# Residual of a two-layer cross-attention made row-major by VectorE's 32x32 squares and a DRAM scratch

**Trace summary.** One profiled execution on the slowest core, in us unless ns is written; L12 is line 12 of the kernel. 1 busy time (PEld: TensorE's weight loads), 2 busy tenths in 40 slices (PEclk: granted clock), 3 DMA queues, 4 the chain that ended last, 5 costly groups with the idle time before them and its releaser, 6 DMA issues.

```text
span 478.6 us, 7462 instructions
## 1 busy us (share of the span) xinstructions
PE 461.3 (96%) x2468; PEld 389.6 (81%) x2468; DVE 343.7 (72%) x493; ACT 237.1 (50%) x385; POOL 276.1 (58%) x261
## 2 busy tenths in 40 slices
PE   8999998999999999999999999999999999999990
PEld 7788886888887888788888888788887888889780
DVE  4985678659774877559774797549784697667977
ACT  6664346533467226732467225743366234747532
POOL 1231074532768555883568556693468637649576
PEclk9999999999999999999999999999999999999996
DMA  8999052200041201310040300510031200010013
GB/s 261 342 306 230 6 131 55 80 0 2 11 123 45 67 0 45 132 47 0 0 131 22 88 0 15 160 44 0 1 105 49 66 1 0 27 62 2 1 45 131
DMA packets 36764, 33.92 MB, mean 71 GB/s; under 512 B 22656, under 2 KB 23424, under 8 KB 36736
## 3 DMA queue, kind: packets, MB, share of 16 engines
q1 hardware_dynamic: 36736, 33.57, 23.2%
HBM read 20.46 MB, written 12.58 MB: 69 GB/s over the span
## 4 chain that ended last, share of the span: by engine, by line
PE 80%; DVE 9%; issue 4%; ACT 4%; POOL 3%; DVEq 0%; ACTq 0%; POOLq 0%
PE acc L373 26%; PE out_ps L373 25%; PE sc_ps L373 13%; PE pT_ps L501 3%; PE acc L409 3%; PE pT_ps L524 2%; DVE pT_s L1050 2%; ACT pT_s L780 1%; PE acc L456 1%; PE acc L455 1%; PE acc L685 1%; DVE mx L1027 1%; POOL xf L1366 1%; POOL s L1361 1%; POOL r L1298 1%
## 5 line engine op out<-in xcount | busy, mean ns | idle before, releaser
L373 PE MATMUL acc<-x_s,w_s 128*128 128x512 f32 x384 | 95.3, 397 | 0.0
L1294 POOL TENSOR_TENSOR s<-s,rden 128x1024 f32<-128x1024 f32 x28 | 58.2, 2078 | 61.4 <-DVE rden L1045 60.7
L373 PE MATMUL out_ps<-wo_s,act_s 128*128 128x512 f32 x360 | 92.1, 401 | 0.5 <-DVE act_s L979 0.4
L373 PEld LDWEIGHTS acc<-x_s,w_s 128*128 128x128 f32 x384 | 70.5, 188 | 14.5
L373 PEld LDWEIGHTS out_ps<-wo_s,act_s 128*128 128x128 f32 x360 | 65.4, 188 | 14.6 <-issue 0.6
L1298 POOL TENSOR_TENSOR r<-r,bcast 128x512 f32<-128x512 f32 x28 | 37.0, 1336 | 41.4 <-ACT r L790 41.4
L774 ACT ACTIVATE s<-s 128x1024 f32<-128x1024 f32 x28 | 29.7, 1062 | 46.8 <-DVE s L1034 46.8
L1050 DVE TENSOR_TENSOR pT_s<-pT_ps,pT_s 128x1024 fp32r<-128x1024 f32 x28 | 33.8, 1206 | 21.7 <-ACT pT_s L780 21.7
L373 PEld LDWEIGHTS sc_ps<-k_bd,q_s 128*128 128x128 f32 x360 | 47.0, 189 | 2.7 <-DVE q_s L979 0.3
L1321 POOL TENSOR_TENSOR r<-r,bcast 128x512 f32<-128x512 f32 x28 | 36.5, 1305 | 21.9 <-ACT r L794 20.8
L373 PE MATMUL sc_ps<-k_bd,q_s 128*128 128x256 f32 x360 | 48.0, 283 | 0.0
(11 more groups left out here) (179 smaller groups left out, 790.4 us busy)
## 6 DMA issues: line engine op xcount, KB each, us to landing
out<-r SPq DMA_DIRECT2D x28, 256.0 KB, 2.0
xf<-xT SPq DMA_DIRECT2D x6, 1024.0 KB, 5.5
xf<-xT SPq DMA_DIRECT2D x8, 256.0 KB, 5.0
cw_b<-cw_scr SPq DMA_DIRECT2D x6, 256.0 KB, 3.8
hf<-w SPq DMA_DIRECT2D x4, 256.0 KB, 4.6
hf<-wkT SPq DMA_DIRECT2D x4, 256.0 KB, 5.9
r<-w SPq DMA_DIRECT2D x1, 1024.0 KB, 7.6
s<-wqT SPq DMA_DIRECT2D x1, 1024.0 KB, 10.4
```

What stands on the lines that cost most here:

```text
L373: mm = pe.matmul(out_ap, stat(a, k), mov(b, k), start=first and k == ks[0] and j == 0, stop=last and k == ks[-1] and j == 2)
L1294: pool.tensor_tensor(p, p, rden[:, t, :].unsqueeze(2).to_broadcast((P, HEADS, KEYS)), ALU.mult).then_inc(p_norm, PART)
```

**Timings so far.**

- time, median of 3: 482.04 us (481.82 to 486.36)
- the profiled execution: 480.42 us, span 478.6 us
- TensorE matmul, busy: 461.3 us (96%)
- VectorE, busy: 343.7 us (72%)
- GpSimd, busy: 276.1 us (58%)
- ScalarE, busy: 237.1 us (50%)
- TensorE in 210 to 265 us: 54.77 of 55.00 us, granted clock 1.00
- chain that ended last: TensorE 80%, VectorE 9%, ScalarE 4%, GpSimd 3%
- DMA: 33.92 MB, mean 71 GB/s

**Reference program.**

```python
# layer 0: hidden_states = x (4, 1024, 512), target = ctx_1024 (4, 64, 512)
scores = einsum('bsd,btd->bst', x, ctx)
ti     = einsum('bst,btd->bsd', softmax(scores), ctx)
h      = tanh(concat([x, ti]) @ trans_W + trans_b) + x
# layer 1: 16 heads of 32 features, 64 keys
Q = h @ Wq.T + bq;  K = ctx @ Wk.T + bk;  V = ctx @ Wv.T + bv
a   = softmax(Q K^T / sqrt(32)) V            # by head
y   = h + (a @ Wo.T + bo)
out = (y - mean(y)) * rsqrt(var(y) + 1e-5) * gamma + beta
```

**Change tried.** The residual is no longer turned by TensorE. Once `h` has been split for the queries, ScalarE adds `bo` to it in place, feature-major. VectorE transposes each chunk in squares of 32x32 into `h_turn`. SyncE writes `h_turn` to a DRAM scratch in four transfers whose access patterns put the squares in their places, and reads it back as row-major tiles into `r` (for the last block into `xf`). The features are regrouped on the host in the weights and in x so that each transfer writes runs of 128 features. One `hf` replaces two; `h_turn` takes the other's space. Layer 0 of the block after next uses the `pT_ps` banks, and some waits that guarded them go.

```diff
+SQUARE = 32
+    h_scr = nc.dram_tensor("h_scr", (2, BLOCK, D), F32, kind="Internal").ap()
...
-        bias = sb("bias", [P, 4, CHUNKS])
-        bcast = sb("bcast", [P, 3, D])
+        bias = sb("bias", [P, 5, CHUNKS])
+        bcast = sb("bcast", [P, 2, D])
-        hf = [sb(f"hf{i}", [P, CHUNKS, BLOCK]) for i in range(2)]
+        hf = sb("hf", [P, CHUNKS, BLOCK])
+        h_turn = sb("h_turn", [P, BLOCK // SQUARE, CHUNKS, SQUARE])
...
# SyncE
+            def store_turned(st, d):
+                sp.wait_ge(h_turned, st.at(d, PER_BLOCK))
+                for i in range(P // SQUARE):
+                    rows_i = slice(i * SQUARE, (i + 1) * SQUARE)
+                    sp.dma_start(h_scr[st.parity(d), :, i * P:(i + 1) * P].rearrange("(j a) n -> a j n", a=SQUARE),
+                                 h_turn[rows_i, :, :, :].rearrange("a j c n -> a j (c n)")).then_inc(h_out[i], 16)
+            def load_rows(st, d, t, dst):
+                if t == 0:
+                    for i in range(P // SQUARE):
+                        sp.wait_ge(h_out[i], st.at(d, PER_BLOCK))
+                sp.dma_start(dst[:, t, :], h_scr[st.parity(d), t * P:(t + 1) * P, :]).then_inc(h_rows_in[t], 16)
+            def load_residual(st, t):
+                if st.has_prev:
+                    sp.wait_ge(r_free[t], st.at(0, 0))
+                elif t == 0:
+                    sp.wait_ge(w_lo["wo"], CHUNKS)
+                load_rows(st, 0, t, r)
             def step(st):
...
+                store_turned(st, 0)
...
-                if st.has_prev:
-                    for t in range(TILES):
-                        store(st, -1, t)
+                for pair in ((0, 1), (2, 3)):
+                    if st.has_prev:
+                        for t in pair:
+                            store(st, -1, t)
+                    for t in pair:
+                        load_residual(st, t)
...
# TensorE
-            def residual_T(st, t):
-                if t < 2:
-                    pe.wait_ge(pT_lo, st.at(0, PER_BLOCK))
-                else:
-                    pe.wait_ge(hT_copied, st.at(0, PART * (t - 1)))
-                for k in ks:
-                    mm = pe.transpose(hT_ps[t % 2][:, k * P:(k + 1) * P], hf[st.parity(0)][:, k, t * P:(t + 1) * P], ident[:, :])
-                mm.then_inc(hT_done, PART)
...
-                residual_T(st, 0)
-                residual_T(st, 1)
                 layer0_scores(st, 2)
                 output(st, 0, ks[:2])
                 layer0_scores_T(st, 2)
                 output(st, 0, ks[2:])
                 attn_scores(st, 1, 0)
-                residual_T(st, 2)
                 output(st, 1)
+                output(st, 2, ks[:2])
                 layer0_probs_T(st, 2)
-                residual_T(st, 3)
-                output(st, 2)
+                output(st, 2, ks[2:])
...
# ScalarE
+            def h_bias(st, d, c):
+                if c < CHUNKS - 1:
+                    act.wait_ge(h_lo, st.at(d, PART * (c + 1) if c < CHUNKS - 2 else PER_BLOCK))
+                else:
+                    act.wait_ge(h_lo_last, st.at(d, PER_BLOCK))
+                act.activation(hf[:, c, :], hf[:, c, :], ACT.Identity, bias=bias[:, 4, c:c + 1]).then_inc(h_biased, PART)
-            def residual(st, t):
-                act.wait_ge(hT_done, st.at(0, PART * (t + 1)))
-                if st.has_prev:
-                    act.wait_ge(r_free[t], st.at(0, 0))
-                act.copy(r[:, t, :], hT_ps[t % 2]).then_inc(hT_copied, PART)
...
                 probs_T_hi(st, 2)
                 if prev:
                     normalise(st, -1, 1)
+                q_split(st, 1, 0)
+                q_split(st, 1, 1)
                 for c in range(3):
-                    q_split(st, 1, c)
+                    h_bias(st, 1, c)
+                q_split(st, 1, 2)
                 if prev:
                     normalise(st, -1, 2)
                 probs_T_hi(st, 3)
                 if prev:
                     normalise(st, -1, 3)
+                h_bias(st, 1, 3)
...
-                residual(st, 0)
-                residual(st, 1)
                 scores0(st, 2)
                 probs0_exp(st, 2)
-                residual(st, 2)
+                probs_exp(st, 1, 0)
                 probs0_T(st, 2)
-                probs_exp(st, 1, 0)
-                residual(st, 3)
...
# VectorE
+            def turn(st, d, c):
+                if c == 0:
+                    if d:
+                        for i in range(P // SQUARE):
+                            dve.wait_ge(h_out[i], st.at(0, PER_BLOCK))
+                    else:
+                        dve.wait_ge(w_lo["wv"], CHUNKS)
+                dve.wait_ge(h_biased, st.at(d, PART * (c + 1)))
+                dve.transpose(h_turn[:, :, c, :], hf[:, c, :].rearrange("p (j n) -> p j n", n=SQUARE)).then_inc(h_turned, PART)
...
                 probs_T_lo(st, 2)
-                for c in range(3):
-                    q_split(st, 1, c)
+                q_split(st, 1, 0)
+                q_split(st, 1, 1)
+                turn(st, 1, 0)
+                q_split(st, 1, 2)
                 probs_T_lo(st, 3)
+                turn(st, 1, 1)
                 q_split(st, 1, 3)
...
                 for c in range(CHUNKS):
                     attended_lo(st, c)
+                turn(st, 1, 2)
+                turn(st, 1, 3)
                 probs0(st, 2)
                 residual_stats(st, 0)
...
# VectorE, ahead of the first step
             sums(first, 0, 0)
+            for c in range(CHUNKS):
+                turn(first, 0, c)
             shifted(first, 0, 1)
...
# GpSimd
-            def residual_bias(st, t):
-                pool.wait_ge(hT_copied, st.at(0, PART * (t + 1)))
-                pool.tensor_tensor(r[:, t, :], r[:, t, :], bcast[:, 0, :], ALU.add).then_inc(hT_biased, PART)
...
# host
+    def regroup(a):
+        a = np.asarray(a)
+        return a.reshape(P // SQUARE, CHUNKS, SQUARE, *a.shape[1:]).swapaxes(0, 1).reshape(a.shape)
```

More of the change, by code:

```diff
@@ L155, in l0_bank @@
             sc0, sc1 = sc_ps[:, 0:BLOCK], sc_ps[:, BLOCK:2 * BLOCK]
-            return (acc[0], sc0, sc1) if d == 0 else (hT_ps[0], hT_ps[1], hT_ps[0]) if d == 1 else (acc[0], acc[1], acc[0])
+            return (acc[0], sc0, sc1) if d == 0 else (pT_banks[0], pT_banks[1], pT_banks[0])
         q_ps = [*out_ps, *acc]
         att_ps = [sc_ps[:, 0:BLOCK], sc_ps[:, BLOCK:2 * BLOCK], *acc]
-        hT_ps = [pT_ps[:, i * D:(i + 1) * D] for i in range(2)]
+        pT_banks = [pT_ps[:, i * D:(i + 1) * D] for i in range(2)]
         att6_ps = [*out_ps, *acc]
@@ L166, in build @@
         att7_ps = [[pair[c // 2][:, c % 2 * HALF:(c % 2 + 1) * HALF] for c in range(CHUNKS)] for pair in (sc_banks, acc)]
-        hT7_ps = [*hT_ps, *sc_banks]
         out7_ps = [out_ps[0], sc_banks[0], out_ps[1]]
-        out7_last_ps = [sc_banks[1][:, 0:HALF], hT_ps[0][:, 0:HALF]]
+        out7_last_ps = [sc_banks[1][:, 0:HALF], pT_banks[0][:, 0:HALF]]
         r7 = xf
@@ L174, in flat @@
             return ap.rearrange("p a b -> p (a b)").rearrange("p (c n) -> p c n", n=n)
-        raw = {"ctx": flat(s[:, 2:3, :], BATCHES * KEYS), "w2": hf[0], "wk": hf[1], "w1": r, "wq": flat(s[:, 0:2, :], D),
-               "wv": hf[1], "wo": r}
+        staged = flat(h_turn[:, :, :, :].rearrange("p j c n -> p j (c n)"), D)
+        raw = {"ctx": flat(s[:, 2:3, :], BATCHES * KEYS), "w2": hf, "wk": staged, "w1": r, "wq": flat(s[:, 0:2, :], D),
+               "wv": staged, "wo": r}
         w2_s, wk_s = (pT_s[:, :, i * CHUNKS:(i + 1) * CHUNKS, :] for i in range(2))
@@ L184, in build @@
         v_out = pT_s[:, :, 0:2, :]
-        k_ps = [bank[:, 0:BATCHES * KEYS] for bank in (*hT_ps, *out_ps)]
+        k_ps = [bank[:, 0:BATCHES * KEYS] for bank in (*pT_banks, *out_ps)]
         bias_in, rows_in = sem("bias_in"), sem("rows_in")
@@ L201, in build @@
         kv_mm, kv_hi, kv_lo = sem("kv_mm"), sem("kv_hi"), sem("kv_lo")
[L203 to L207, removed]
+        l0_scores, p0T_done, l0_proj, q_proj, scores, pT_done, av, out_proj = (
+            sem(n) for n in ("l0_scores", "p0T_done", "l0_proj", "q_proj", "scores", "pT_done", "av", "out_proj"))
+        p0_exp, p0T_copied, x_hi, tanh_done, h_hi, exp_done, pT_hi, q_hi, att_hi, h_biased = (
+            sem(n) for n in ("p0_exp", "p0T_copied", "x_hi", "tanh_done", "h_hi", "exp_done", "pT_hi", "q_hi", "att_hi", "h_biased"))
         p0_step, softmax_step, h_sum, h_lo_last, q_lo, pT_lo, att_lo, r_sum, ln_stats, last_root_step, ln_done, var_made, std_done, last_tile_done, shift_step = (
@@ L217, in build @@
         last_stored = sem("last_stored")
-        sum7_step, av7, att7_hi, att7_lo, hT7_done, hT7_copied, hT7_biased, stats7_step = (
-            sem(n) for n in ("sum7_step", "av7", "att7_hi", "att7_lo", "hT7_done", "hT7_copied", "hT7_biased", "stats7_step"))
-        x_lo, h_lo, p_norm, hT_biased, y_step = (sem(n) for n in ("x_lo", "h_lo", "p_norm", "hT_biased", "y_step"))
```

(96 more changed lines are left out.)

**Outcome.** Run time went down by 1.5%.

The changed kernel took 474.51 us (median of four, 474.13 to 476.18), the kernel before 481.93 us on the same chip: a ratio of 0.9848, 95% interval 0.9805 to 0.9891. The interval is wide: one of the four executions of the kernel before took 486.36 us. The profiled execution spans 472.3 us, 6.3 us less than the 478.6 us of before.

A forecast was written before the change was run, and what follows sets the result against it. TensorE was taken to bound the kernel in every full block. From 482.04 us: -14.0 for transposes, +2.1 for probability copies, +3.2 in the opening, +0.5 at the end, giving 473.8 us, range 469.0 to 479.0.

The forecast's parts named there:

- the transposes: In eight blocks, 128 residual transposes of 0.109 us each leave TensorE's path: 14.0 us less.
- The last probability tile's copy: After the queries, three ScalarE biases need 2.4 us of a 2.06 us gap; TensorE waits 0.3 us more: seven blocks, +2.1 us.
- The opening: Block 0's four VectorE turns enter the chain of maxima and sums: 2.8 us, with waiting for the biases 3.2 us.
- The tail: At the end the saving passes through the disappearing GpSimd bias chain, but VectorE's last additions may keep 0.5 us.
- The strongest rival: VectorE's 128x512 transpose costs some 2 us; opening and blocks lose, about 488 us; slower by over 1% was given 0.05.
- The turns fit into the steady steps: In each block VectorE's turns fit its 2.94 us gap ahead of the layer-0 softmax.
- The trip through DRAM: The added trip has some 20 us before its rows are wanted, so it should hide.

**Why the prediction was right.**

The forecast was 473.8 us, and 474.51 us was measured, inside the range of 469.0 to 479.0. Its reason held: TensorE bounds the kernel, and the change takes work off TensorE. Of its four terms the transposes were right in size, and so by the trace was the price of block 0's turns; the steps gave back more than forecast and at another place, and the tail kept nothing. That the time came within 0.7 us is partly chance: the errors partly cancelled, and the medians moved by 7.4 us where the profiled spans moved by 6.3.

**The main cause: 128 transposes leave TensorE.** The forecast priced them at 14.0 us, all on the path. With as many transposes of 128x128 put back into the changed kernel as idle work it took 486.18 us beside 480.97 us of the kernel before, 12.5 us more than the changed kernel's ratio of 0.9848 gives, and 12.2 us more than the changed kernel with other tile addresses took on the same chip (473.98 us). They also hide a pause of some 0.4 us per step that the changed kernel has without them, so their net price is under 14. The ScalarE copies and GpSimd bias adds that left as well gave nothing visible: with the transposes back and those still gone, the kernel's tail was as long as before, 59.6 us.

**The last probability tile's copy, forecast at +0.3 us in each of seven blocks: this step failed.** ScalarE has a gap of 2.06 us after the splits of the queries; three in-place biases were to overfill it, to delay the copy of the tile's transposed probabilities, and to make TensorE, which waited 0.23 us for that copy, wait longer. They take 0.65 us each, not 0.80. The timeline of the changed kernel shows the gap filled and not overrun:

```profile
249.95 1.94 ACT L792 ACTIVATE hf<-hf,bias 128x512 f32<-128x512 f32 x3
...
251.99 1.09 PE L529 MATMUL pT_ps<-ident,s 128*128 128x128 f32 x8
252.16 0.69 ACT L757 ACTIVATE q_s<-acc,bias 128x512 fp32r<-128x512 f32 x1 [0.27 <-PE acc L408]
...
253.46 1.00 ACT L780 CAST pT_s<-pT_ps 128x1024 fp32r<-128x1024 f32 x1
...
256.43 5.06 POOL L1300 TENSOR_TENSOR x_s<-xf,x_s 128x512 fp32r<-128x512 f32 x4 [1.83 <-ACT x_s L743]
```

The copy starts 1.47 us after TensorE's transposes of that tile (251.99 us), where it took 1.54 before, and TensorE's products on that tile start 0.04 us after its group before them. More was lost at two places that the forecast did not name. First, the fourth bias stands in ScalarE's queue ahead of the splits of x for the block after next; GpSimd's low parts of x come later (they end at 261.49 us), and TensorE, which comes sooner without the transposes, waits for them ahead of the layer-0 scores: in the step before this one 2.26 us for pause and scores where the scores took 1.83. With that bias moved behind the splits the pause went, and a step fell from 53.66 to 53.22 us. Second, twelve products that stream the split x or the split h (`x_s`, `act_s`) take 2.80 us and not 2.76, some 0.27 us per step, because the tiles' addresses moved with the sizes of two small tiles: at their old addresses the changed kernel took 2.76 again and 0.9826 of the time before, and the kernel before with its tiles 16 bytes later took 1.0039 of it. So this step gained 1.03 us of the 1.77 us of its transposes. All six together gained 6.9 us of 10.6: they gave back about 3.7 us where 2.1 were forecast.

**The opening, forecast at +3.2 us: right in its mechanism and in the turns' price, short of the whole.** VectorE's softmax is the chain there, and block 0's turns (VectorE's transposes by 32x32) stand in it: 0.65 us of wait for the bias and 2.52 us of transposes, 3.17 us. The last pieces of the first queries came 4.18 us later. Of the rest, 0.40 us was there ahead of the turns, and 0.66 us is VectorE's add of h and x, which took 1.61 us where it took 0.95: it starts at 72.90 us, 0.22 us after a GpSimd subtract of 1.29 us, and ends 0.54 us after that one. The Trainium skill, "SBUF — State Buffer", section "SBUF: two separate sides", says that a VectorE operation with two SBUF inputs and a GpSimd operation that reads SBUF exclude each other; by that rule, the trace agrees, as the add for another chunk took 0.69 us at 77.77 us, where GpSimd was idle. Cutting block 0's turns and biases to 32 rows returned 2.12 us of the opening in the trace; the timed ratio (0.9848, 0.9828 to 0.9868) did not show it, so the price in the timed median is not settled.

**The tail, forecast to keep 0.5 us: it kept nothing.** It shortened by 3.57 us, the 32 transposes' 3.5. The GpSimd chain that the chain of waits showed there fell away with them, but was no extra gain.

**The strongest rival** was a VectorE transpose of some 2 us for 128x512, with which the change would lose. It takes 0.70 us for 128x512, as the reduce of the same size that it was priced by (0.69):

```profile
L1058 DVE STREAM_TRANSPOSE h_turn<-hf x32: 668/701/712, 63.1 to 418.6; 128x512 f32<-128x512 f32 x32
```

The Trainium skill, "Vector Engine (DVE) Microarchitecture Reference", section "The reshape front-end and per-opcode configuration", has the 32x32 transpose sustain one element per cycle per lane. The row agrees in so far as the transpose takes as long as the reduce of the same size. The turns fit into the steady steps as forecast: from 205.27 to 258.93 us the chain of waits is TensorE's but for 0.18 us. The trip through DRAM hid: 4.4 and 2.7 us in the median, and no wait of the chain in a block ends with it.

The sum by the profiled executions: opening +4.2, transposes -14.1 (six steps of 1.77 and 3.5 in the tail), given back in the steps +3.7, rest of the tail -0.1, that is -6.3 us of span. The forecast's -8.2 us had too little by 1.6 us for the steps and by 1.0 us for the opening, and the tail too dear by 0.6.

**What to carry to other kernels.**

Work taken off a bounding TensorE comes back at its issue time, here 0.109 us per 128x128 transpose, less what the engines behind it now make it wait for. Look for each wait that the removed work was hiding, since a helper's queue order (one 0.7 us bias ahead of the splits) can cost a quarter of a step's gain. What an added operation costs depends on where its engine is the chain: four VectorE transposes per block vanish in the steady steps and cost about 3 us once, in the opening of the trace. When a small tile changes size, compare the times of the products on the tiles allocated behind it.

**What the runs showed of the hardware.**

The time of a product depended on where its tiles lie in SBUF: twelve 128x512 products on the split x or the split h took 2.76 us, and 2.80 with every tile behind the biases moved by 16 bytes and the program otherwise unchanged; the whole kernel took 0.39% longer (0.24 to 0.54%). Products that stream `wo_s`, which lies ahead of the biases and did not move, took 2.79 to 2.81 us in these kernels. Those that stream the queries or the attention's probabilities, on tiles that moved by 2032 bytes in the changed kernel, kept their 1.43 and 2.72 us. A move by 1920 bytes, which keeps the remainder by 128, did not restore the 2.76; the old addresses did.

After a wait of 2.58 us TensorE's granted clock fell in the changed kernel. Its busy times by stretch (length, busy us and count of each engine, then granted clock, DMA share, GB/s):

```profile
60.00:68.00 8.00, 5.43 (x32) 4.36 (x30) 7.24 (x10) 5.11 (x9) 4.55 (x4) 1.00 0.48 131
68.00:72.00 4.00, 3.99 (x22) 3.90 (x23) 2.79 (x4) 1.63 (x2) 2.27 (x2) 0.68 0.66 123
72.00:76.00 4.00, 4.00 (x20) 3.32 (x20) 2.52 (x2) 1.40 (x2) 2.60 (x3) 0.89 0.97 197
```

A mean of 0.68 mixes the levels of 1.2 and 2.4 GHz. VectorE was the chain there: its maxima of the third tile follow those of the second by 5.05 us with the lower clock and by 5.03 in the kernel before, so the clock moved nothing that these rows show. With block 0's turns cut, the wait was 0.47 us and the clock stayed at 1.00 from 60 to 84 us. But the wait alone did not decide it: with the tile of biases at 192 bytes TensorE waited 2.59 us at the same place, and the clock stayed at 1.00 from 60 to 98 us. With the fourth bias later in ScalarE's queue the wait was 2.58 us again, and the clock stayed at 1.00 until 76 us and then fell to 0.80 (76 to 80 us), where TensorE was busy for 1.67 of 4.00 us. There it may have cost something: twelve products took 3.72 us where they took 3.04 in the changed kernel.
